# Reordering the start of a transformer block: a load on another queue, an earlier normalise, fewer warm-up products

### What is the reference?

```python
x = x + attention(_ln_c(x))          # its own layer norm, Wq Wk Wv Wg Wo, 8 heads of 32, softmax over 64 keys
t = to_tokens(x)                     # 6144 tokens of 64
t = t + ffn(_ln_t(t))                # gate logits, top 2 of 8, softmax of the two, gelu(xW1+b1)W2+b2
```

### What was edited?

The load of tiles 2 to 5 of x moves from ScalarE's queue (third there) to SyncE's (third there), and the mask's load now waits for the first load of x, not for the second. On VectorE the first normalise goes ahead of the statistics of groups 1 and 2. On TensorE there are four warm-up products in place of six, the second half of the key weights comes right behind the first, and the second transpose goes ahead of the spread of b2. On ScalarE the second key weight evacuation goes ahead of the first evacuation of z.

```diff
 TURNS = (
-    (X_T, 0, 1), (B2, 0, 0), (X_T, 1, 2), (KEY, 0, 1), ...
+    (X_T, 0, 1), (X_T, 1, 2), (B2, 0, 0), (KEY, 0, 1), ...
...
             sp.dma_start(x_all[:, 0:GP, :], x[:, 0:GP, :]).then_inc(x_loaded, 16)
             sp.dma_start(const[:, :], consts).then_inc(const_loaded, 16)
-            sp.wait_ge(x_rest_loaded, 16)
+            sp.dma_start(x_all[:, GP:TILES, :], x[:, GP:TILES, :]).then_inc(x_rest_loaded, 16)
+            sp.wait_ge(x_loaded, 16)
             sp.dma_start(mask_bias[:, :, :], mask).then_inc(mask_loaded, 16)
...
                 act.dma_start(wqk_in[:, b, :], wqk[:, b, :]).then_inc(wqk_loaded[b], 16)
-            act.dma_start(x_all[:, GP:TILES, :], x[:, GP:TILES, :]).then_inc(x_rest_loaded, 16)
...
             key_weights(0)
+            key_weights(1)
             z_evac(0)
-            key_weights(1)
             z_evac(1)
             b2_evac()
...
             first_norm_stats(0)
             first_mean_variance(0)
+            first_normalised(0)
             first_norm_stats(1)
             first_mean_variance(1)
             first_norm_stats(2)
-            first_normalised(0)
             first_mean_variance(2)
...
-            warm_up(6)
+            warm_up(4)
             key_weights(0)
+            key_weights(1)
             x_transpose(0)
-            key_weights(1)
+            x_transpose(1)
             spread_b2()
-            x_transpose(1)
             fill_keys(0)
```

More of the change, by code:

```diff
@@ L63 @@
 TURNS = (
-    (X_T, 0, 1), (B2, 0, 0), (X_T, 1, 2), (KEY, 0, 1), (KEY, 1, 2), (X_T, 2, 0), (SCORE, 0, 1), (X_T, 3, 0),
+    (X_T, 0, 1), (X_T, 1, 2), (B2, 0, 0), (KEY, 0, 1), (KEY, 1, 2), (X_T, 2, 0), (SCORE, 0, 1), (X_T, 3, 0),
     (KEY, 2, 2), (SCORE, 1, 0), (KEY, 3, 1), (SCORE, 2, 2), (VAL, 0, 0), (GATE, 0, 2), (SCORE, 3, 1),
```

### What does the profiler show before the change?

One profiled execution on the slowest core, in us unless ns is written; L12 is line 12 of the kernel. 1 busy time (PEld: TensorE's weight loads), 2 busy tenths in 40 slices (PEclk: granted clock), 3 DMA queues, 4 the chain that ended last, 5 costly groups with the idle time before them and its releaser, 6 DMA issues.

```text
span 58.6 us, 2999 instructions; the slowest of 8 cores (58.2 to 58.6 us)
## 1 busy us (share of the span) xinstructions
PE 51.2 (87%) x1268; PEld 38.2 (65%) x1268; DVE 41.5 (71%) x174; ACT 39.7 (68%) x91; POOL 34.4 (59%) x48
## 2 busy tenths in 40 slices
PE   3999998999739999993999999999999999998600
PEld 2546367556215879772879879759879696698500
DVE  1831946968999999959987286945927999148860
ACT  0530078678999799799779869599974474996000
POOL 4806476034599898994482998055987007995000
PEclk9999999999999999999999999999999999999998
DMA  0581190899810000000000000000000100100001
GB/s 0 160 200 34 52 291 14 240 352 257 159 75 11 0 11 0 6 17 0 0 11 0 0 11 0 0 11 0 0 11 0 45 0 11 45 0 17 0 9 36
DMA packets 1885, 3.06 MB, mean 52 GB/s; under 512 B 592, under 2 KB 1488, under 8 KB 1744
## 3 DMA queue, kind: packets, MB, share of 16 engines
q1 hardware_dynamic: 1440, 2.41, 14.4%
q10 hardware_dynamic: 432, 0.46, 2.8%
HBM read 2.67 MB, written 0.20 MB: 49 GB/s over the span
## 4 chain that ended last, share of the span: by engine, by line
PE 61%; ACT 13%; DVE 10%; issue 6%; POOL 5%; ACTq 1%; DVEq 0%
PE ps L903 16%; PE ps L912 15%; PE ps L747 9%; ACT hid L382 6%; PE ps L786 4%; PE ps L843 3%; PE ps L752 3%; ACT keys L348 3%; PE ps L878 2%; PE ps L859 2%; PE ps L833 2%; ACT prob L367 2%; DVE score L505 2%; POOL prob L299 2%; POOL score L294 2%
## 5 line engine op out<-in xcount | busy, mean ns | idle before, releaser
L382 ACT ACTIVATE hid<-ps,const 128x256 f32<-128x256 f32 x48 | 18.7, 498 | 4.7 <-PE ps L903 4.7
L912 PEld LDWEIGHTS ps<-w_sb,hid 128*64 128x64 f32 x384 | 11.8, 138 | 1.8 <-ACT hid L382 1.5
L912 PE MATMUL ps<-w_sb,hid 128*64 128x64 f32 x384 | 12.6, 223 | 0.2 <-ACT hid L382 0.2
L903 PE MATMUL ps<-z,w_sb 64*64 64x256 f32 x192 | 11.6, 379 | 0.0
L277 POOL TENSOR_TENSOR b_parts<-b_all,wexp 128x512 f32<-128x512 f32 x6 | 6.2, 1057 | 5.5 <-DVE wexp L591 5.5
L903 PEld LDWEIGHTS ps<-z,w_sb 64*64 64x64 f32 x192 | 6.8, 133 | 2.4
L607 DVE SCALAR_TENSOR_TENSOR x_all<-ps,wexp,x_all 128x64 f32<-128x64 f32 x22 | 5.2, 276 | 4.2 <-PE ps L912 4.0
L294 POOL TENSOR_TENSOR score<-score,row_max 128x512 f32<-128x512 f32 x6 | 6.3, 1042 | 3.1 <-DVE row_max L509 3.1
L299 POOL TENSOR_TENSOR prob<-prob,row_inv 128x512 f32<-128x512 f32 x6 | 6.3, 1042 | 2.9 <-DVE row_inv L517 2.9
L747 PE MATMUL ps<-warm 128*64 128x256 f32 x12 | 5.4, 638 | 1.0 <-DVE warm L640 1.0
L843 PE MATMUL ps<-ident,prob 64*64 64x64 f32 x192 | 4.1, 223 | 0.9 <-ACT vals L354 0.9
(11 more groups left out here) (77 smaller groups left out, 87.0 us busy)
## 6 DMA issues: line engine op xcount, KB each, us to landing
w_sb<-in_w SPq DMA_DIRECT2D x1, 1024.0 KB, 6.3
w_sb<-in_w SPq DMA_DIRECT2D x1, 512.0 KB, 7.8
wqk_in<-in_wqk ACTq DMA_DIRECT2D x2, 160.0 KB, 3.6
wgvo_in<-in_wgvo SPq DMA_DIRECT2D x1, 320.0 KB, 3.2
mask_bias<-in_mask SPq DMA_DIRECT2D x1, 192.0 KB, 2.4
x_all<-in_x ACTq DMA_DIRECT2D x1, 128.0 KB, 4.2
out<-x_all SPq DMA_DIRECT2D x2, 64.0 KB, 1.6
x_all<-in_x SPq DMA_DIRECT2D x1, 64.0 KB, 3.1
```

The source lines that it names most:

```text
L382: last = a_.activation(hid[:, m, e, :], pair_of(HIDDEN, u)[:, e, GT * f:GT * f + GT], ACT.Gelu, bias=col(K_B1 + 2 * (m % BP) + e))
L903: last = t_.matmul(dst[half(b), e, GT * f:GT * f + GT], w1_sb[half(e), c:c + C], z2[half(e), g, :], start=True, stop=True)
L912: last = t_.matmul(y_ps(u, k)[half(i), e, :], hid[:, 2 * u + f, e, tok], w2_sb[:, 2 * (2 * (u % EP) + f) + e, :], start=(f == 0), stop=(f ...
```

### What were the times without the change?

| what | before |
|---|---|
| time, median of 3 (lowest to highest) | 61.12 us (61.12 to 61.16) |
| profiled execution: time, span of the slowest core | 60.76 us, 58.6 us |
| granted TensorE clock of that core | 0.997 |
| busy share PE, DVE, ACT, POOL | 87%, 71%, 68%, 59% |
| first key weight products (L752), start and end | 5.30 to 7.19 us |
| second key weight products | 7.40 to 8.05 us |
| first transpose (L772), start | 7.12 us |
| second transpose, start | 8.49 us |
| small key fills (L786), start | 8.62 and 9.46 us |
| mask issue on SyncE (L230) | 5.83 us |

### What was expected?

The prediction took a start that hops between engines to bound the kernel up to about 11 us. Taking 0.27 us from 61.12 us gave 60.85 us; it predicted 60.88 us, range 60.5 to 61.2.

### Did it help?

New time over old: 1.0735, so slower.

The changed kernel takes 66.12 us (median of 5, 65.42 to 67.43), the kernel before 61.12 us beside it: ratio 1.0735, interval 1.069 to 1.078. It was forecast as 0.2 us faster and is 5.0 us slower. The ratio is from the executions in which the two dies agree; in each of the five, at least four of the eight cores show the same lowered clock.

A forecast was written before the change was run, and what follows sets the result against it.

The forecast's parts named there:

- The small key fills come 1.1 us earlier: Start of the kernel: second transpose ahead of b2 spread moves two small key fills forward about 1.1 us; 0.28 us is left.
- 0.27 us are won at the end: Second bias addition on VectorE waits for scores 0.27 us earlier, ScalarE's key evacuations likewise; 61.12 us becomes 60.85.
- What is won at 11 us reaches the end nearly whole: After about 11 us: the same engines work with small gaps, so the gain should reach the end nearly whole.
- Two warm-up products only held TensorE up: Start on TensorE: two of six warm-up products, which held it until 6.35 us, can go.
- The slower case: Mask and value weights share DMA engines with x; statistics slip, first bias addition 0.2 us later; about 61.35 us, chance 0.15.

### Why was the prediction wrong?

**Main cause.** The change is slower because TensorE's granted clock falls to 0.81 of full speed at about 14 us on most cores and stays there. The kernel before had a mean clock of 0.988 or more on every core, in its profiled execution and in seven more that ran beside a second measurement of the changed kernel on one chip, where the changed kernel fell again. In the profiled execution of the changed kernel TensorE is busy 43.6 of the 46 us from 14 to 60 us (95%), where in that of the kernel before it was busy 38.5 of the 44.6 us from 14 us to the end (86%); of the chain of work that ended last it is 71%, where it was 61%. What the clock costs is read from one execution of the changed kernel with its loads put back (rest of x on ScalarE's queue, the mask behind it). Two cores at a mean clock near 1.0 ended at 57.9 and 58.1 us, four near 0.855 at 61.9 to 62.7 us (mean 62.4), so the clock costs 4.4 us. The kernel before has 58.7 us on that chip (median of its cores), so the new order had won 0.7 us and 3.7 us are left; with the loads put back the kernel was slower by just that (64.87 against 61.16 us). The Trainium skill describes this level (TensorE: Matmul & The Clock Gate, "Seeing it yourself": a peak-current limit that takes a whole die to 13/16).
**Second cause.** The early loads. Putting them back took the changed kernel from 66.6 us (65.5 to 68.0) to 64.9 us (64.8 to 65.1); the loads alone made the kernel before 0.9% slower (ratio 1.0046 to 1.0131). What they bring are stops, in which TensorE stands still, mostly in the middle of a group of products, and nothing in the profile ends the wait. Stops of 0.29 us or more are on 21 of 56 profiled cores with the early loads, up to 2.76 us, and on 2 of 32 with the old ones (0.81 and 0.59 us); the longest came with some 3 us at half clock, in one case 7. On the slowest core of the changed kernel a stop of 1.60 us stands on top of the lower clock: it ends at 63.9 us, the five others at 0.81 at 62.1 to 62.7.

How the loads make the stops is argued, not shown. With the mask asked for at 3.3 us instead of 5.8, the weights of the experts (1.5 MB) are asked for at 8.1 us instead of 9.4. Blocks of 16 KB of instructions come over the same DMA engines, and every stop over 0.7 us is on a core where such a block moved at 13.5 us or later. But no run moved such a block by itself, that the block is TensorE's is an inference, and five cores had a late block and no stop. The Trainium skill describes such fetches (Runtime: NRT & Kernel Launch, "Instruction fetch mechanics": each sequencer fetches its next 16 KiB block over a DMA queue of its own), and calls their cost mostly hidden. Blocks of 16 KB on a queue of their own agree with the traces; whether up to 2.8 us of a fetch was not hidden here depends on the argument above.

Point by point:

- *The small key fills come 1.1 us earlier, and VectorE gives back all but 0.28 us, as it reaches the later statistics at 6.3 us whenever x arrives.* Right in kind, in part by luck. The first small key fill started at 7.40 us (8.62 before). The later statistics started at 6.29 us on the slowest core, but because the rest of x came late: VectorE had ended the first normalise at 5.65 us and waited 0.64 us, and on the other cores they started at 5.64 to 6.37 us. The last normalise ended at 9.68 us and the first scores started at 10.15 us, both as forecast.
- *0.27 us are won at the end.* The term was mis-sized: the fourth transpose began while the first scores still drained, at 10.61 us and not 10.80, so the second bias addition and the first exponential were 0.51 us early. On a chip where the clock held, with the old loads and two extra products in the idle stretch ahead of the first scores, the new order gave a ratio of 0.9935 (0.9904 to 0.9965), or 0.4 us.
- *"What is won at 11 us reaches the end nearly whole."* This is the step that failed. It took the clock of before, 0.997, as given for the new order. The clock was 0.855 on the slowest core, 0.81 from about 14 us on, and with the stops that turned 0.51 us won at the first exponential into 5.0 us lost. The forecast never asked what removing TensorE work, and moving it, does to the clock.
- *Two warm-up products only held TensorE up.* Wrong for the kernel before: four in place of six, alone, cost 2.3 us (ratio 1.036), as half of its cores fell to half clock at 8 us. In the changed order the second key weight product and the transposes cover part of the same time: on the same chip none of the eight profiled cores of the changed kernel was at half clock between 8 and 14 us. In the first measurement two of eight were, from about 11 us.
- *The slower case named shared DMA engines and put it at 61.35 us.* The early loads did cost time, but not where it was looked for: the first bias addition was not late (11.10 us, 11.12 before), and TensorE stood still at 15 to 18 us, for up to 2.8 us on a core. The lower clock, the larger part, was no case of the forecast.

**Still open.** What in the changed order lets the clock fall to 0.81. It is not the loads, as it came with them put back. The idle stretch at 9 us, the shorter warm-up and the mere earliness of the dense work remain, alone or together. It also needs the chip, or the moment: in four executions on a second chip the changed kernel never showed 0.81, nor did its variants there and on a third. Every run that filled the stretch with extra products or restored the six warm-up products fell on those two, so none of them tells the three apart, and neither can be called a repair.

### What carries over to other kernels?

Before taking idle-looking products off TensorE, read the clock row and ask what the engine does in the microseconds around the gap that this opens: two products fewer, and nothing else, cost this kernel 2.3 us. A new order of the start can move the clock of everything behind it: some half a microsecond won was paid for with 4.4 us of lower clock, and only a run shows that. Starting a large load earlier than its data is needed is not free either; look for waits that end on nothing, and try the old place of the load. A variant is a repair only where the unrepaired kernel, run beside it on the same chip, shows the damage.

### What was not expected of the hardware?

- The same changed kernel takes 65.5 to 68.0 us on one chip and 61.0 to 62.9 us on another, where the kernel before differs by 0.6% (61.16 and 60.8 us).
- Cores are spared the 0.81 clock in pairs, 0 and 1, 2 and 3 and so on, in all seven executions in which only some cores have it. In one profiled execution both cores of the pair had run at half clock from about 11 to 14 us and still finished first, at 59.4 and 59.8 us against 62.1 to 63.9. In another only one of the two had, so half clock on the core itself is not what spares it.
- The fall to 0.81 comes between 14.0 and 15.0 us on every core that has it, in all three profiled executions that show it, whatever the loads.
- One line, two warm-up products fewer, cost the kernel before 3.6% on a chip that shows no 0.81 at all.
